# Attention value product: both halves of the probabilities in one 448-column matmul, partial results added on VectorE

**Profile.** The page is one execution under the profiler, slowest core; times in us unless marked ns, Lnnn a source line. Parts: engine busy times, 40 slices in busy tenths (PEclk is TensorE's granted clock), DMA queues, the critical chain, the costliest instruction groups (busy, mean ns, idle before and its releaser), DMA issues. The chain is left out here.

```text
span 2799.7 us, 46384 instructions
## 1 busy us (share of the span) xinstructions
PE 2573.4 (92%) x16266; PEld 2385.8 (85%) x16266; DVE 1703.4 (61%) x2745; ACT 1337.9 (48%) x2313; POOL 454.2 (16%) x745
## 2 busy tenths in 40 slices
PE   5799999679999999999999999999999877999279
PEld 4578887679999999999999999999999766989257
DVE  9766555345666665666666666666666455247842
ACT  5411111234555554555555555555555335358832
POOL 3201110001111111111111111111111155001000
PEclk9899999899999999999999999999999888999689
DMA  6622221453322223222232322222222062012411
GB/s 197 186 71 72 79 74 52 142 168 97 84 72 83 77 73 105 73 83 77 73 105 73 84 76 72 74 79 80 76 74 66 5 193 72 28 51 101 165 38 53
DMA packets 174986, 245.25 MB, mean 88 GB/s; under 512 B 11163, under 2 KB 140187, under 8 KB 174852
## 3 DMA queue, kind: packets, MB, share of 16 engines
q1 hardware_dynamic: 173572, 236.21, 28.5%
q10 hardware_dynamic: 1280, 7.35, 0.6%
HBM read 197.37 MB, written 46.14 MB: 87 GB/s over the span
## 5 line engine op out<-in xcount | busy, mean ns | idle before, releaser
L131 PE MATMUL psum<-p_wh,p_ch 128*125 128x256 f32 x1536 | 442.9, 288 | 0.9 <-DVE p_kt L1373 0.9
L132 PE MATMUL psum<-p_wl,p_ch 128*125 128x256 f32 x1536 | 431.8, 281 | 0.0
L133 PE MATMUL psum<-p_wh,p_cl 128*125 128x256 f32 x1536 | 431.8, 281 | 0.0
L131 PE MATMUL psum<-p_ch,p_wh 128*128 128x374 f32 (+1 forms) x1024 | 344.4, 336 | 11.4 <-DVE p_cl L1364 11.4
L1320 ACT ACTIVATE p_p<-psum,p_negm 112x751 f32<-112x751 f32 x256 | 224.9, 884 | 260.9 <-DVE p_negm L1392 247.7
L133 PE MATMUL psum<-p_ch,p_wl 128*128 128x374 f32 (+1 forms) x1024 | 344.0, 336 | 0.5 <-issue 0.5
L132 PE MATMUL psum<-p_cl,p_wh 128*128 128x374 f32 (+1 forms) x1024 | 342.8, 335 | 0.0
L1373 DVE TENSOR_TENSOR p_kt<-psum,p_kt 64x376 fp32r<-64x376 f32 (+1 forms) x256 | 140.1, 547 | 260.8 <-ACT p_kt L1303 259.0
L131 PEld LDWEIGHTS psum<-p_wh,p_ch 128*125 128x125 f32 x1536 | 285.5, 186 | 1.1 <-DVE p_kt L1373 1.1
L132 PEld LDWEIGHTS psum<-p_wl,p_ch 128*125 128x125 f32 x1536 | 286.0, 186 | 0.0
L133 PEld LDWEIGHTS psum<-p_wh,p_cl 128*125 128x125 f32 x1536 | 285.3, 186 | 0.0
(11 more groups left out here) (269 smaller groups left out, 5838.3 us busy)
## 6 DMA issues: line engine op xcount, KB each, us to landing
kv_land<-in_ctx_t SPq DMA_DIRECT2D x256, 376.0 KB, 3.2
p_q<-scratch_qT SPq DMA_DIRECT2D x64, 224.0 KB, 3.7
p_wq<-in_w_q SPq DMA_DIRECT2D x24, 384.0 KB, 3.6
scratch_wdq<-p_wt SPq DMA_DIRECT2D x24, 384.0 KB, 2.6
kv_wland<-in_wkv SPq DMA_DIRECT2D x8, 1024.0 KB, 8.6
p_ctxn<-in_ctx SPq DMA_DIRECT2D x8, 896.0 KB, 8.5
scratch_qT<-p_stage SPq DMA_DIRECT2D x32, 224.0 KB, 1.9
scratch_aT<-p_ao SPq DMA_DIRECT2D x64, 112.0 KB, 1.7
```

The source lines that it names most:

```text
L131: nc.tensor.matmul(out, a_hi, b_hi, start=first, stop=False)
L132: nc.tensor.matmul(out, a_hi, b_lo, start=False, stop=False)
L133: return nc.tensor.matmul(out, a_lo, b_hi, start=False, stop=last)
```

**Old kernel.**

| | before |
|---|---|
| device time, median of 3 | 2800.38 us (2799.18 to 2804.65) |
| profiled execution: its time / its span | 2801.46 us / 2799.7 us |
| PE busy | 2573.4 us (92%), 16266 matmuls |
| DVE busy | 1703.4 us (61%) |
| ACT busy | 1337.9 us (48%) |
| transposed probabilities, ScalarE copy 125x448 (L1328) | 544 ns mean |
| transposed probabilities, VectorE subtract 125x448 (L1404) | 619 ns mean |
| value product, matmuls at L1512 and at L1514 | 768 and 768 |

**Task.**

```python
q = _split_heads(jnp.einsum('bnd,df->bnf', x, Wq))
kv = jnp.einsum('bmc,cf->bmf', context, Wkv)
k, v = jnp.split(kv, 2, axis=-1)
k, v = (_split_heads(k), _split_heads(v))
...
k = jnp.concatenate((nk, k), axis=-2)
v = jnp.concatenate((nv, v), axis=-2)
q = q * scale
sim = jnp.einsum('bhid,bhjd->bhij', q, k)
attn = jax.nn.softmax(sim, axis=-1)
out = jnp.einsum('bhij,bhjd->bhid', attn, v)
```

**Change tried.**

`ph` and `pl` become one tile `pt`, in which the high and the low part of the same 125 context rows lie side by side. A takes both as one moving operand of 448 columns, so bank 5 holds the products with the high parts in columns 0 to 223 and those with the low parts in 224 to 447. ScalarE copies 448 columns, VectorE adds 448 columns to `both` and then adds the two halves of `both` into `ao`. A new semaphore `ao_ready` releases the store.

```diff
--- before.py
+++ after.py
@@ -1146,8 +1146,9 @@
         q32 = m.sb("q32", [P, HG, S])
         qh, ql = m.sb("qh", [P, 2, HG, S], F32R), m.sb("ql", [P, 2, HG, S], F32R)
         p = m.sb("p", [TT, 4, MP])
-        ph, pl = m.sb("ph", [P, 4, 2 * S], F32R), m.sb("pl", [P, 4, 2 * S], F32R)
-        tmp = m.sb("tmp", [DH, 2, S])
+        pt = m.sb("pt", [P, 4, 2, 2, S], F32R)
+        tmp = m.sb("tmp", [DH, 2 * S])
+        both = m.sb("both", [DH, 2 * S])
         ao = m.sb("ao", [P, 2, 2, S])
         negm, rsum, rinv = m.sb("negm", [TT, 4]), m.sb("rsum", [TT, 4]), m.sb("rinv", [TT, 4])
         hold = m.sb("hold", [TT, 4])
@@ -1161,7 +1162,7 @@
         null_in, null_own, null_row = s("null_in"), s("null_own"), s("null_row")
         sc_ready, mx_done, exp_done = s("sc_ready"), s("mx_done"), s("exp_done")
         rinv_done, norm_done = s("rinv_done"), s("norm_done")
-        at_ready, at_hi, at_done = s("at_ready"), s("at_hi"), s("at_done")
+        at_ready, at_hi, at_done, ao_ready = s("at_ready"), s("at_hi"), s("at_done"), s("ao_ready")
         pj_ready, pj_hi, pj_lo = s("pj_ready"), s("pj_hi"), s("pj_lo")
         ao_out = [s(f"ao_out{i}") for i in range(4)]
 
@@ -1169,6 +1170,13 @@
 
             if not isinstance(value, int) or value > 0:
                 e.wait_ge(sem, value)
+
+        def half_of_p(rows, h, c, part):
+
+            return pt[0:rows, (3 * h + c) % 4, :, part, :]
+
+        def turned(rows, c):
+            return psum[0:rows, 4 + c % 2, 0:2 * S].rearrange("p (a t) -> p a t", a=2)
 
         def group(i):
 
@@ -1217,7 +1225,7 @@
                         sp.dma_start(q32[DH * half:DH * (half + 1)], src).then_inc(q_in, 16)
 
                 def store(u, par, g, b, pr):
-                    sp.wait_ge(at_done, u * 16 + (8 * pr + 8 + 2))
+                    sp.wait_ge(ao_ready, u * HG + (2 * pr + 2 + 1))
                     dst = d["aT"][bass.ds(g * GW + pr * P, P), bass.ds(b * S, S)]
                     sp.dma_start(dst, ao[:, par, pr, :]).then_inc(ao_out[2 * par + pr], 16)
 
@@ -1325,12 +1333,11 @@
                             h, c = int(step[1]), int(step[2])
                             rows = ROWS + (c == 2)
                             act.wait_ge(at_ready, u * 16 + (4 * h + c + 1))
-                            nc.scalar.activation(ph[0:rows, (3 * h + c) % 4, :], psum[0:rows, 4 + c % 2, 0:2 * S],
-                                                 ACT.Copy).then_inc(at_hi, 1)
+                            nc.scalar.activation(half_of_p(rows, h, c, 0), turned(rows, c), ACT.Copy).then_inc(at_hi, 1)
                         elif step[0] == "A":
                             h = int(step[1])
                             act.wait_ge(at_ready, u * 16 + (4 * h + 4))
-                            nc.scalar.activation(tmp[:, h % 2, :], psum[DH:P, 5, 0:S], ACT.Copy).then_inc(at_hi, 1)
+                            nc.scalar.activation(tmp[:, :], psum[DH:P, 5, 0:2 * S], ACT.Copy).then_inc(at_hi, 1)
 
                 act.sem_inc(exp_done, 2)
                 for step in ("K", "c0", "c1", "c2", "c3"):
@@ -1401,18 +1408,22 @@
                             h, c = int(step[1]), int(step[2])
                             rows = ROWS + (c == 2)
                             dve.wait_ge(at_hi, u * 16 + (4 * h + c + 1))
-                            v.tensor_tensor(pl[0:rows, (3 * h + c) % 4, :], psum[0:rows, 4 + c % 2, 0:2 * S],
-                                            f(ph[0:rows, (3 * h + c) % 4, :]), ALU.subtract).then_inc(at_done, 1)
+                            v.tensor_tensor(half_of_p(rows, h, c, 1), turned(rows, c), f(half_of_p(rows, h, c, 0)),
+                                            ALU.subtract).then_inc(at_done, 1)
                         elif step[0] == "A":
                             h = int(step[1])
                             dve.wait_ge(at_hi, u * 16 + (4 * h + 4))
+                            dve.wait_ge(ao_ready, u * HG + h + 1)
+                            v.tensor_tensor(both[:, :], psum[0:DH, 5, 0:2 * S], tmp[:, :], ALU.add).then_inc(at_done, 1)
                             if h % 2 == 0:
                                 dve.wait_ge(ao_out[2 * par + h // 2], turn * 16 + 16)
-                            v.tensor_tensor(ao[DH * (h % 2):DH * (h % 2 + 1), par, h // 2, :], psum[0:DH, 5, 0:S],
-                                            tmp[:, h % 2, :], ALU.add).then_inc(at_done, 1)
+                            dve.wait_ge(at_done, u * 16 + (4 * h + 4 + 2))
+                            v.tensor_tensor(ao[DH * (h % 2):DH * (h % 2 + 1), par, h // 2, :], both[:, 0:S],
+                                            both[:, S:2 * S], ALU.add).then_inc(ao_ready, 1)
 
                 dve.sem_inc(c_lo, 4)
                 dve.sem_inc(at_done, 2)
+                dve.sem_inc(ao_ready, 1)
                 dve.sem_inc(pj_lo, 2)
                 for i in range(4):
                     dve.sem_inc(ao_out[i], 16)
@@ -1508,11 +1519,9 @@
                             for t in range(6):
                                 rows = ROWS + (t == 5)
                                 slot = (3 * h + t // 2) % 4
-                                cols = slice(S * (t % 2), S * (t % 2 + 1))
-                                nc.tensor.matmul(psum[:, 5, 0:S], v_[0:rows, par, t, h, :], ph[0:rows, slot, cols],
-                                                 start=t == 0, stop=False)
-                                ins = nc.tensor.matmul(psum[:, 5, 0:S], v_[0:rows, par, t, h, :], pl[0:rows, slot, cols],
-                                                       start=False, stop=t == 5)
+                                ins = nc.tensor.matmul(psum[:, 5, 0:2 * S], v_[0:rows, par, t, h, :],
+                                                       pt[0:rows, slot, t % 2].rearrange("p a t -> p (a t)"),
+                                                       start=t == 0, stop=t == 5)
                             ins.then_inc(at_ready, 1)
 
                 for i in range(NP):
```

**Outcome.** Change in run time: -0.26%.

| | before | after |
|---|---|---|
| device time, median of 20 runs each | 2803.89 us (2794.82 to 2810.71) | 2795.52 us (2792.91 to 2802.29) |
| ratio after / before | | 0.9974, 95% interval 0.9967 to 0.9982 |
| profiled execution: its span | 2799.7 us | 2794.4 us |

The kernel became 0.26% faster, 5 to 9 us by the interval. About 14 us were forecast (2786.4 against 2800.4 us).

A forecast was written before the change was run, and what follows sets the result against it. The prediction took TensorE to bound the attention stage. From 2800.4 us it took 15.4 for fewer matmuls and added 1.4 for the last unit's exposed drains: 2786.4 us, range 2780 to 2795.

The forecast's parts named there:

- What bounds the stage: Attention stage: TensorE busy all 300.00 us, so a change is worth what leaves its stream if drains stay hidden.
- What the matmuls are worth: Value product on TensorE: six 448-column matmuls for twelve of 224, 1.22 us instead of 1.34 a head, 15.4 us.
- The interpolation between the 376- and the 512-column matmul: Value product: a 448-column matmul put at about 0.203 us, between 0.172 for 376 columns and 0.23 for 512.
- What the drains cost VectorE: Adds after the value product: VectorE gains about 0.62 us a head, some 15 us, to 208 of 300.
- The step that failed: Attention units before the last: longer drains stay hidden, next scores' softmax having over ten projection matmuls; cost counted as nothing.
- The last unit: Attention's last unit, without projection to hide behind: perhaps 0.4 us a head exposed, 1 to 2 us in all.
- The strongest way to slower: Attention stage: shared bank's longer drain, about 0.8 us, reaches TensorE every head, adding 87 us, 2887 us; chance of slower 0.05.

The follow-up runs named there:

- the drains alone: Kernel before, its twelve 224-column matmuls kept, with drains as long as the change's (448-column copy and add, then a second 224-column operation): 2813.4 us, ratio to before 1.0032.

**Why the prediction was half right.**

The measured outcome, 0.26% faster (0.18 to 0.33%), has two parts, both shown. Merging the value product's twelve matmuls of a head into six takes 0.51 us out of a unit of four heads (49.47 to 48.96), and a new wait of TensorE for VectorE, at the third head's value product of each unit, puts 0.26 us back (49.22). It comes from the longer drain of the second head's result: two adds on VectorE instead of one. Over 31 steps from unit to unit this makes -15.8 and +8.1 us, together -7.7, as an estimate; the ratio of the timed runs gives -7.3.

- **What bounds the stage.** TensorE, busy 300.00 of 300 us: right, and right that the stage pays for what leaves TensorE's stream, as long as no wait enters it.
- **What the matmuls are worth.** Forecast: 0.203 us from one 448-column matmul to the next, 1.22 us instead of 1.34 a head, 15.4 us in all. Measured: 0.203 us and 1.22 us. With the matmuls changed and the drains left as they were, the gain is 0.126 us a head and the kernel took 2785.53 us, a ratio of 0.9934. The interpolation between the 376- and the 512-column matmul held. The Trainium skill, "TensorE: Matmul & The Clock Gate", section "Wait — 56ns, not 53.3ns?", gives back-to-back starts as N / 2.4 GHz plus about 2.5 ns. As an estimate from that page this would be 189 ns for 448 columns and 96 for 224, and six matmuls fewer would be worth only 0.015 us a head. The trace has 203 and 112 ns, 16 to 18 ns over the columns, in a stream where each matmul has its own weight load; whether the loads are the reason was not tested. The measurement decides.
- **What the drains cost VectorE.** Forecast: 0.62 us a head and 208 of 300 us busy. Measured: adds of 615 and 384 ns instead of one of 379, so 0.62, and 209.34 us. Right. The Trainium skill, "VectorE: DVE Perf Modes", section "The TRN2 errata — SBUF-src ops pay a fixed extra latency per instruction", puts a float32 add at (N + 151) / 0.96 ns: as an estimate 391 for 224 elements and 624 for 448. The changed kernel's 384 and 615 ns are within 2% of that, the 379 ns before within 3%.
- **The step that failed: that the drains stay hidden in every unit but the last.** The sum put them at nothing there; they cost 0.26 us a unit, about 8 us. The prediction looked at free time over 300 us and at the next scores' softmax, which has ten matmuls of projection to hide behind. It did not follow what stands behind that softmax in ScalarE's order. Between the split of the context rows into high and low parts and the fourth head's maxima VectorE has no free time, so the second head's adds delay the maxima by 0.65 us. ScalarE, in order, does the exponentials that wait for the maxima, then the projection's copy, then the third head's transposed probabilities; VectorE makes their low parts, and TensorE's third value product needs them. On the way ScalarE waited 0.37 us for TensorE before; the faster matmuls cut that to 0.24. This wait, a start of the copy 0.11 us earlier when it does not wait, and 0.13 us by which the low parts had been ready before TensorE could use them take up most of the delay. What came through, with about 0.1 us that a product loses at its first matmul when it has waited, is 0.26 us a unit. With the drains alone the unit lengthens by 0.13 us. With the whole change but the second head's second add put behind the fourth head's maxima, the unit takes 48.96 us, although VectorE does the same work, and the kernel took 2784.59 us.
- **The last unit.** Forecast: 1 to 2 us exposed. Up to its last value product nothing was lost in the profiled executions (39.81 us after the change, 40.31 before and 39.90 with the matmuls alone). Behind it, where nothing is left to hide the drain, the time from the start of ScalarE's copy to the end of the last add was 1.61 us against 0.77 before, so about 0.8 us was exposed.
- **The strongest way to slower** had the right two ends, the drain reaching TensorE through VectorE's fixed order. But it went by the shared bank and by every head, at 0.8 us each. What the traces show goes by the maxima and ScalarE's order, at one head of four, and most of the delay is taken up on the way.

The time forecast, 2786 us, is near the 2784.59 us that the kernel takes with that one add moved, and in part by luck: a gain of 14 us was forecast, and that kernel's ratio gives 18 (14 to 22). The kernel before, taken as 2800.38 us from three runs, measured 2803.89 over twenty; the range, 2780 to 2795 us, ended half a microsecond under the measured median. Single executions of one kernel lie 0.3 to 0.6% apart (2792.91 to 2802.29 and 2794.82 to 2810.71 us), and in the two profiles the part ahead of the first projection matmul of this phase, which the change leaves alone, took 621.1 and 623.9 us. So a difference this small is read in the unit's length, not in one execution's time.

**What to carry to other kernels.**

Work given to an engine that is two thirds busy is free only where that engine waits within the chain it stands in: follow what comes behind it in order on its own engine and on the next ones, up to the bounding engine, and take off the added time each wait for something else that stands on the way. Here 0.65 us of work met 0.35 us of slack on ScalarE and 0.13 us of margin on TensorE, and the rest was paid. A faster stream on the bounding engine shrinks such waits too: ScalarE's went from 0.37 to 0.24 us. When such work must be added, put it, where the order allows, behind the instruction that others wait for, where the engine would stand idle.

**What the hardware showed that was not expected.**

A hole of 0.26 us in TensorE's stream is invisible in its busy time: 300.00 of 300 us, whether a unit takes 49.22 or 48.96. It shows as idle time of the weight loads (0.21 us ahead of that one) and in the distance of the same instruction from unit to unit, which repeats to 0.01 us.
